# A decoder layer's gated recurrence: dots and decays in 4 by 4 quads, and the solve's terms and errors in PSUM

**Trace summary.** One profiled execution on the slowest core, in us unless ns is written; L12 is line 12 of the kernel. 1 busy time (PEld: TensorE's weight loads), 2 busy tenths in 40 slices (PEclk: granted clock), 3 DMA queues, 4 the chain that ended last, 5 costly groups with the idle time before them and its releaser, 6 DMA issues.

```text
span 764.0 us, 12315 instructions; the slowest of 8 cores (758.3 to 764.0 us)
## 1 busy us (share of the span) xinstructions
PE 630.1 (82%) x3740; PEld 421.2 (55%) x3744; DVE 548.6 (72%) x1534; ACT 329.9 (43%) x863; POOL 380.0 (50%) x926
## 2 busy tenths in 40 slices
PE   3899868888888888888888885978677699889997
PEld 0333447666776766777667774336355344655333
DVE  6598287999899999999999998544659515574111
ACT  0667613544455445454454441432551475162211
POOL 6022177788788988889888895005007070200000
PEclk9899988998999999999999997898867889899999
DMA  3122500000000000000000000515200000353520
GB/s 86 41 62 67 134 1 1 2 0 1 2 1 1 2 1 2 1 1 2 1 1 2 1 1 1 144 50 187 69 1 1 2 11 2 111 199 124 172 77 8
DMA packets 12641, 30.05 MB, mean 39 GB/s; under 512 B 2544, under 2 KB 9328, under 8 KB 10272
## 3 DMA queue, kind: packets, MB, share of 16 engines
q1 hardware_dynamic: 12576, 29.26, 12.3%
HBM read 29.13 MB, written 0.13 MB: 38 GB/s over the span
## 4 chain that ended last, share of the span: by engine, by line
PE 35%; DVE 20%; POOL 20%; issue 10%; ACT 4%; POOLq 0%; DVEq 0%; ACTq 0%
POOL scratch L463 6%; DVE scratch L1689 5%; PE PS L1554 4%; PE PS L1123 4%; PE PS L1133 3%; PE PS L1442 2%; DVE scratch L1929 2%; PE PS L1298 2%; PE PS L1533 2%; PE PS L1144 2%; PE PS L1487 2%; PE PS L1344 1%; DVE scratch L1677 1%; PE PS L1430 1%; POOL scratch L611 1%
## 5 line engine op out<-in xcount | busy, mean ns | idle before, releaser
L1689 DVE TENSOR_TENSOR scratch<-scratch 128x96 f32<-128x96 f32 (+2 forms) x320 | 132.4, 431 | 4.5 <-POOL scratch L618 0.6
L1123 PE MATMUL PS<-scratch 128*128 128x128 f32 x512 | 72.3, 295 | 3.1 <-DVE scratch L1683 2.3
L1123 PEld LDWEIGHTS PS<-scratch 128*128 128x128 f32 x512 | 70.3, 213 | 5.3 <-issue 2.5
L810 ACT ACTIVATE scratch<-PS 128x128 f32<-128x128 f32 x126 | 28.3, 275 | 96.8 <-PE PS L1157 96.8
L1072 PE MATMUL PS<-xT,scratch 128*128 128x512 f32 x128 | 60.7, 622 | 3.5 <-ACT betaT L754 2.1
L463 POOL TENSOR_TENSOR scratch<-scratch,A 128x192 f32<-128x192 f32 (+2 forms) x90 | 61.2, 680 | 4.7
L1144 PE MATMUL PS<-scratch 128*128 128x72 f32 x252 | 41.7, 288 | 21.6 <-ACT scratch L810 21.6
L1661 DVE SCALAR_TENSOR_TENSOR scratch<-PS,cw,scratch 128x511 f32<-128x511 f32 (+2 forms) x72 | 48.5, 742 | 13.9 <-ACT scratch L774 13.6
L1144 PEld LDWEIGHTS PS<-scratch 128*128 128x128 f32 x252 | 34.2, 197 | 35.4 <-issue 35.4
L1157 PE MATMUL PS<-ident,scratch 128*128 128x128 f32 x126 | 27.1, 298 | 30.8 <-DVE scratch L1747 30.8
L1133 PE MATMUL PS<-scratch 128*128 128x128 f32 x256 | 46.4, 338 | 6.4 <-POOL scratch L602 6.4
(11 more groups left out here) (281 smaller groups left out, 1615.1 us busy)
## 6 DMA issues: line engine op xcount, KB each, us to landing
scratch<-w_gate_up SPq DMA_DIRECT2D x10, 1024.0 KB, 9.6
scratch<-w_qkva SPq DMA_DIRECT2D x32, 128.0 KB, 2.2
kept<-w_gate_up SPq DMA_DIRECT2D x4, 1024.0 KB, 7.2
scratch<-w_down SPq DMA_DIRECT2D x10, 128.0 KB, 8.1
kept<-w_o SPq DMA_DIRECT2D x1, 1024.0 KB, 10.0
kept<-slots SPq DMA_DIRECT2D x1, 1024.0 KB, 5.1
KQ<-w_gate_up SPq DMA_DIRECT2D x1, 1024.0 KB, 6.1
VO<-w_gate_up SPq DMA_DIRECT2D x1, 1024.0 KB, 4.9
```

The costliest lines, as they stand in the source:

```text
L1123: ins = nc.tensor.matmul(PS[:, DOT_FIRST[m % 2], s * 2 * NP * C:(s + 1) * 2 * NP * C].rearrange("p (a t) -> p a t", t=C), pick[:, s, :], o ...
L1689: return nc.vector.tensor_tensor(out=out, in0=N[m % 3][:, s0:s0 + HALF, y, :, t0:t1].rearrange("p s n t -> p n t s"), in1=err.unsqueeze(2) ...
```

**Timings so far.**

| What | Value |
|---|---|
| Time, median of 3 (lowest to highest) | 767.94 us (766.36 to 767.97) |
| Span of the profiled execution, slowest core | 764.0 us |
| Spans of the eight cores | 758.3 to 764.0 us |
| Busy over the span: TensorE, VectorE, ScalarE, GpSimd | 82%, 72%, 43%, 50% |
| From 180 to 440 us, inside the recurrence: TensorE, VectorE, ScalarE, GpSimd | 220.9, 243.1, 124.0, 216.0 of 260 us |
| Granted TensorE clock from 180 to 440 us | 0.93 |

**Computes.**

```python
err = jnp.einsum('bhvk,bhk->bhv', S, kt) - vt
Sn = at[..., None] * S - bt[..., None, None] * err[..., None] * kt[:, :, None, :]
ot = jnp.einsum('bhvk,bhk->bhv', Sn, qt)
```

**Patch.** The dots, the decays and their product are laid out as four quads of four target by four source tokens, the source innermost (three quads are used). The decays inside a half are worked out row by row, the quad between the halves as an outer product. The ends (prefixes and suffixes) are copied by ScalarE. Terms, errors and the effects times the prefixes are kept in PSUM, and the two turned-error tiles share one bank and one copy. The core of the diff:

```diff
+        DEC = cut(2 * NP * NB * BQ).rearrange("p (u n b c) -> p u n b c", u=2, n=NP, b=NB)
+        PREF = cut(NP * NB * C)
...
-        X = cut(NP * C * (HALF + 1)).rearrange("p (n t c) -> p n t c", n=NP, t=C)
-        Y = cut(NP * HALF * (HALF + 1)).rearrange("p (n t c) -> p n t c", n=NP, t=HALF)
-        ERR = cut(2 * NP * C).rearrange("p (u n t) -> p u n t", u=2, n=NP)
-        EFK = cut(NP * C).rearrange("p (n t) -> p n t", n=NP)
+        DOTS = 2 * NP * BQ
+        n_mem = cut(3 * DOTS)
+        N = [n_mem[:, DOTS * i:DOTS * (i + 1)].rearrange("p (y n c) -> p y n c", y=2, n=NP) for i in range(3)]
+        TERMS = NP * HALF * (HALF + 1)
+        X = PS[:, SOLVE_BANK, 0:2 * TERMS].rearrange("p (f n t c) -> p f n t c", f=2, n=NP, t=HALF)
+        ERR = PS[:, SOLVE_BANK, 2 * TERMS:2 * TERMS + NP * C].rearrange("p (n t) -> p n t", n=NP)
...
-        def decays_from(o, d):
-            n = ROW * (C - d)
-            return DEC[:, o % 2, :, d - 1:d - 1 + n].rearrange("p b (s c) -> p b s c", c=ROW)[:, :, :, 0:C * NP:C]
-        def work_out_decays(eng, me, o, distances):
-            for d in distances:
-                me.settle()
-                me.did(eng.tensor_tensor(out=decay_diag(o % 2, d), in0=decays_from(o, d), in1=chunk_rows(A, o)[:, :, d:C],
-                                         op=ALU.mult))
-        def decay_ends(eng, me, o):
-            u = o % 2
+        def half_decays(u):
+            return DEC[:, u].rearrange("p n b (q c) -> p (n b q) c", c=2 * QUAD)[:, :, 0:QUAD].rearrange(
+                "p (n k) (t s) -> p n k t s", n=NP, s=HALF)
+        def work_out_decays(eng, me, o, part):
+            D, K = half_decays(o % 2), 2 * NB
+            a = A[:, :, o * CH:(o + 1) * CH].rearrange("p n (k t) -> p n k t", t=HALF)
+            if part == 0:
+                for t in range(1, HALF):
+                    me.settle()
+                    me.did(eng.tensor_tensor(out=D[:, :, :, t, 0:t], in0=D[:, :, :, t - 1, 0:t],
+                                             in1=a[:, :, :, t].unsqueeze(3).to_broadcast([P, NP, K, t]), op=ALU.mult))
+                return
+            blocks = DEC[:, o % 2].rearrange("p n b c -> p (n b) c")
+            prefix = PREF.rearrange("p (b f t) -> p b f t", f=2, t=HALF)
             me.settle()
-            rect = DEC[:, u, :, 0:BLK].rearrange("p b (s n t) -> p b s n t", s=C, n=NP)
-            eng.tensor_copy(Suf[:, u], rect[:, :, :, :, C - 1].rearrange("p b s n -> p b n s")).then_inc(decays_ready, 1)
-            eng.tensor_tensor(out=Pre[:, u, :, :, 1:C + 1], in0=rect[:, :, 0],
-                              in1=chunk_rows(A, o)[:, :, 0].unsqueeze(3).to_broadcast([P, NB, NP, C]),
+            wait(eng, decay_ends_kept, o)
+            me.link(eng.tensor_tensor(out=PREF.rearrange("p (n k t) -> p n k t", n=NP, t=HALF), in0=D[:, :, :, :, 0],
+                                      in1=a[:, :, :, 0].unsqueeze(3).to_broadcast([P, NP, K, HALF]), op=ALU.mult))
+            me.link(eng.tensor_tensor(out=blocks[:, :, QUAD:2 * QUAD].rearrange("p b (t s) -> p b t s", s=HALF),
+                                      in0=blocks[:, :, QUAD - HALF:QUAD].unsqueeze(2).to_broadcast([P, NP * NB, HALF, HALF]),
+                                      in1=prefix[:, :, 1].unsqueeze(3).to_broadcast([P, NP * NB, HALF, HALF]), op=ALU.mult))
+            eng.tensor_tensor(out=prefix[:, :, 1], in0=prefix[:, :, 1],
+                              in1=prefix[:, :, 0, HALF - 1:HALF].to_broadcast([P, NP * NB, HALF]),
                               op=ALU.mult).then_inc(decays_ready, 1)
...
-                for g in range(GN):
-                    wait(act, errors_turned_ready, GN * m + g + 1)
-                    wait(act, effects_ready, m)
-                    wait(act, state_change_ready, 2 * (m // NB - 1))
-                    nc.scalar.activation(WT[:, m // NB % 2, g], PS[:, W_BANK + g, 0:P], ACT.Copy).then_inc(errors_turned_kept, 1)
+                wait(act, errors_turned_ready, m + 1)
+                wait(act, effects_ready, m)
+                wait(act, state_change_ready, 2 * (m // NB - 1))
+                nc.scalar.activation(WT[:, m // NB % 2].rearrange("p g v -> p (g v)"), PS[:, W_BANK, 0:GN * P],
+                                     ACT.Copy).then_inc(errors_turned_kept, 1)
...
+            def decay_ends(o):
+                u = o % 2
+                wait(act, decays_ready, o + 1)
                 wait(act, errors_ready, NB * (o - 1))
-                nc.scalar.activation(decay_diag(o % 2, 1), A[:, :, o * CH:(o + 1) * CH].rearrange("p n (b t) -> p b t n", b=NB)[:, :, 1:C],
-                                     ACT.Copy).then_inc(one_step_decays_ready, 1)
+                wait(act, errors_rescaled, (NB - 1) * (o - 1))
+                nc.scalar.activation(Pre[:, u, :, :, 1:C + 1].rearrange("p n b t -> p (n b) t"),
+                                     PREF.rearrange("p (b t) -> p b t", t=C), ACT.Copy)
+                nc.scalar.activation(Suf[:, u].rearrange("p n b (f s) -> p (n b) f s", f=2),
+                                     DEC[:, u].rearrange("p n b c -> p (n b) c")[:, :, QUAD:3 * QUAD].rearrange(
+                                         "p b (f c) -> p b f c", f=2)[:, :, :, QUAD - HALF:QUAD],
+                                     ACT.Copy).then_inc(decay_ends_kept, 1)
...
-                        PS[:, DOT_FIRST[m % 2], s * 2 * NP * C:(s + 1) * 2 * NP * C].rearrange("p (a t) -> p a t", t=C),
+                        PS[:, DOT_FIRST[m % 2], :].rearrange("p (a t s) -> p a t s", t=C, s=HALF)[:, :, :, s],
...
+                wait(pe, errors_turned_kept, m)
+                eff = PS[:, W_BANK, EFF_AT:EFF_AT + 2 * NP * (C + 1)].rearrange("p (y n t) -> p y n t", y=2, n=NP)
                 for g in range(GN):
-                    wait(pe, errors_turned_kept, GN * (m - 1) + g + 1)
-                    ins = nc.tensor.matmul(
-                        PS[:, EFF_BANK, EFF_AT + g * 2 * HG * (C + 1):EFF_AT + (g + 1) * 2 * HG * (C + 1)].rearrange("p (a t) -> p a t", t=C + 1),
-                        WT[:, o % 2, g], GM[:, o % 2, g, :, :, c0:c0 + C + 1].rearrange("p y h t -> p (y h) t"),
-                        start=True, stop=True)
+                    ins = nc.tensor.matmul(eff[:, :, HG * g:HG * (g + 1)], WT[:, o % 2, g], GM[:, o % 2, g, :, :, c0:c0 + C + 1],
+                                           start=True, stop=True)
...
-                D = decay_rect(u, i)
-                nc.vector.tensor_tensor(
-                    out=N[m % 3][:, 0:HALF].rearrange("p s y n t -> p s y (n t)"),
-                    in0=PS[:, DOT_FIRST[m % 2], :].rearrange("p (s y j) -> p s y j", s=HALF, y=2),
-                    in1=D[:, 0:HALF].rearrange("p s n t -> p s (n t)").unsqueeze(2).to_broadcast([P, HALF, 2, NP * C]), op=ALU.mult)
-                second = PS[:, DOT_SECOND, :].rearrange("p (s y n b t) -> p s y n b t", s=HALF, y=2, n=NP, b=2)
-                for y in range(2):
-                    ins = nc.vector.tensor_tensor(out=N[m % 3][:, HALF:C, y, :, HALF:C], in0=second[:, :, y, :, b],
-                                                  in1=D[:, HALF:C, :, HALF:C], op=ALU.mult)
-                ins.then_inc(decayed_dots_ready, 1)
+                dve.wait_ge(decays_ready, m // NB + 1)
+                D = DEC[:, u, :, i].unsqueeze(1)
+                nc.vector.tensor_tensor(out=N[m % 3][:, :, :, 0:2 * QUAD],
+                                        in0=PS[:, DOT_FIRST[m % 2], :].rearrange("p (y n c) -> p y n c", y=2, n=NP),
+                                        in1=D[:, :, :, 0:2 * QUAD].to_broadcast([P, 2, NP, 2 * QUAD]), op=ALU.mult)
+                nc.vector.tensor_tensor(out=N[m % 3][:, :, :, 2 * QUAD:3 * QUAD],
+                                        in0=PS[:, DOT_SECOND, b * 2 * NP * QUAD:(b + 1) * 2 * NP * QUAD].rearrange(
+                                            "p (y n c) -> p y n c", y=2, n=NP),
+                                        in1=D[:, :, :, 2 * QUAD:3 * QUAD].to_broadcast([P, 2, NP, QUAD]),
+                                        op=ALU.mult).then_inc(decayed_dots_ready, 1)
             def by_errors(out, m, s0, y, t0, t1, err):
+                from_half = N[m % 3][:, y, :, s0 // HALF * 2 * QUAD:].rearrange("p n (t s) -> p n t s", s=HALF)
                 return nc.vector.tensor_tensor(
-                    out=out, in0=N[m % 3][:, s0:s0 + HALF, y, :, t0:t1].rearrange("p s n t -> p n t s"),
+                    out=out, in0=from_half[:, :, t0 - s0:t1 - s0],
                     in1=err.unsqueeze(2).to_broadcast([P, NP, t1 - t0, HALF]), op=ALU.mult)
...
-                eff = PS[:, EFF_BANK, EFF_AT:EFF_AT + 2 * NP * (C + 1)].rearrange("p (g y h t) -> p g y h t", g=GN, y=2, h=HG)
-                pre = Pre[:, o % 2, i].rearrange("p (g h) t -> p g h t", g=GN)
+                eff = PS[:, W_BANK, EFF_AT:EFF_AT + 2 * NP * (C + 1)].rearrange("p (y n t) -> p y n t", y=2, n=NP)
+                pre = Pre[:, o % 2, :, i]
```

(34 more changed lines are left out.)

**Forecast.** The prediction took a loop through VectorE, GpSimd and TensorE, 23.96 us a group, as the bound; 1.5 + 0.7 + 0.7 - 0.2 = 2.7 us a group, times 15, saves 40 us: 728 us, range 706 to 752.

**Outcome.** Run time went down by 4.0%.

The changed kernel takes 737.78 us (median of four runs, 737.24 to 737.82) against 767.96 us before in the same comparison; the ratio is 0.9596, with a 95% interval of 0.9575 to 0.9617. That is 30.2 us less. The profiled execution has a span of 735.9 us on its slowest core, and 732.5 to 735.9 over the cores.

What follows compares the result with a forecast made beforehand.

Steps and rivals of the forecast that it cites:

- The bound is a loop through VectorE, GpSimd and TensorE, and only relief of several engines counts: Recurrence, four-block group: 23.96 us chain through three engines; time saved on VectorE alone would run into GpSimd; the change relieves both.
- The dots take 4.1 us on the chain: TensorE's dots in the group's chain, from 282.89 us: about 4.1 us, holding back the turned errors.
- GpSimd's decay work becomes 1.5 us a group shorter: GpSimd's decays, each group: eight instructions of 5.7 us become six of perhaps 4.2 us with gaps, 1.5 us less.
- VectorE's products gain 0.1 us each because one operand lies in PSUM: VectorE's block solve: five products by errors, right side and written errors save about 0.1 us each, 0.7 us a block.
- Products that leave scratch (VectorE's buffers in SBUF) shorten GpSimd's own work, by 0.7 us a group: GpSimd's own work in the recurrence: shorter once VectorE's products leave scratch, an estimated 0.7 us a group.
- The joined copy costs 0.2 us: Turned errors, before the effects: one 256-column copy that waits for both transposes costs an estimated 0.2 us.
- The sum, 2.7 us a group: Recurrence, each group: 1.5 + 0.7 + 0.7 - 0.2 = 2.7 us saved, times 15 groups = 40 us.
- the limit of anything larger: TensorE in the recurrence, busy 221 of 260 us: limits any gain larger than the summed 40 us.

**Why the prediction was nearly right, and which steps of it missed.**

The forecast was 728 us, within 706 to 752; the kernel took 737.78. The direction and the range held, and the gain was 30 us where 40 were forecast. Its sum came nearer than its reasons, and that is in part luck: the shorter path, which was all that it summed, took 14.1 us from the loop, and gains that it had not summed, 10.4 us by the clock and 4.3 ahead of the loop, made up for the rest. By the path alone, an estimate from these numbers, the kernel would have taken about 754 us, outside the range.

The main cause of the gain is in the loop of the recurrence, from the first eviction of a block's effects to the last, which went from 372.4 to 347.9 us. It has two halves. First, TensorE's clock. In the kernel before, the granted clock fell to 0.50 (1.2 GHz) in the third block of most groups of four, just as TensorE's products of keys with keys and queries (the dots) for the blocks to come were due; they took 4.1 us instead of 2.9. Holding the clock with four idle products a group, and changing nothing else in the kernel before, shortened the loop by 10.4 us, to 362.0. Second, a path that is shorter at full clock: 23.15 us a group before, 22.19 after, 14.1 us of the loop. Another 4.3 us came from an earlier start of the loop. Three clears on GpSimd had held up VectorE there; with them put back into the changed kernel the loop began 3.3 us later and the kernel took 742.69 us. Where the other 1 us comes from stays open.

Two parts of the change were also run by themselves: the PSUM part (terms, errors and effects in PSUM, one copy of the turned errors) on the kernel before, and the layout part (quads, decays row by row, ends on ScalarE) as the changed kernel with terms and errors back in scratch. Step by step:

- *The bound is a loop through VectorE, GpSimd and TensorE, and only relief of several engines counts.* That held: the PSUM part alone left the loop at 374.4 us, the layout part alone at 369.6, and both gave 347.9. Much of that gap is the clock, which fell in 13 or 14 of 15 groups with the layout alone. With idle products that held it, the layout alone gave 353.3 us, against 362.0 for the kernel before with the same products.
- *The dots take 4.1 us on the chain.* This step failed: it took as fixed a length that was the clock's. The granted clock of the recurrence, 0.93, was in the table and was read as a mean; a window on the dots shows 0.50 there. Ahead of them TensorE had waited 3.97 - 2.40 = 1.57 us before (for VectorE's errors, for the copies and for GpSimd's mask), and 2.91 - 1.97 = 0.94 us after. What tips the clock in one group and not in the next was not settled: in the changed kernel's profile the one group where it fell had waited 0.96 us, like its neighbours.
- *GpSimd's decay work becomes 1.5 us a group shorter.* Right in size: the eight instructions took 5.44 us by their means and the six take 3.96. GpSimd has left the chain, but by itself that was not worth 1.5 us: with these instructions and the new layout alone, groups took 23.9 us as before while the clock fell, and 22.5 to 23.1 with the clock held.
- *VectorE's products gain 0.1 us each because one operand lies in PSUM.* The size is about right: 381 to 296 ns for 128 elements, and a block's solve from 4.15 to 3.28 us, 0.87 where 0.7 was put. The reason holds for a part only. With PSUM alone the product of 128 took 391 ns; with the layout alone 332, and the one of 256 elements 424 in place of 611. The solve took 3.71 us with the one and 3.59 with the other. The two durations that the prediction compared, 381 against 280 ns, differed in the step between elements as well as in the operand's place: in the old layout a product read its source tokens 512 bytes apart, in the new one four lie side by side. The Trainium skill, SBUF — State Buffer, under Door 1: The DMA port swizzle, says that SBUF, where scratch lies, has lines of 16 bytes and that each access that crosses to a new line pays a penalty. The trace agrees that the step costs: 599 against 415 ns for the same product with its errors in PSUM.
- *Products that leave scratch (VectorE's buffers in SBUF) shorten GpSimd's own work, by 0.7 us a group.* Right in direction, and too small: with the PSUM part alone GpSimd's first inverse product fell from 365 to 268 ns, and its busy time in a group from 20.03 to 17.53 us. In the other direction, with the layout alone the 96-element product took 433 ns, from 324 to 934, and with both parts 257, from 250 to 264. The Trainium skill, SBUF — State Buffer, under Who interferes with whom, says that a VectorE instruction with two inputs in SBUF contends with a GpSimd one that reads there, and one with a single such input, outside the modes that take two ports, does not. These numbers agree. It is a reason why the layout gives more with the PSUM part.
- *The joined copy costs 0.2 us.* Right for one block: TensorE's wait ahead of the effects went from 0.35 to 0.57 us. But it stands on TensorE's queue in all four blocks of a group, and was counted once.
- *The sum, 2.7 us a group.* This step failed too. The savings of the engines were at least as large as put (VectorE 0.87 us a block, GpSimd's busy time 20.03 to 16.64 us in a group), but they were added up as if the chain would go on through these two engines. At full clock a group became 0.96 us shorter, and 23.96 - 22.19 = 1.77 us where the clock had fallen before. The prediction named TensorE as the limit of anything larger; it was the limit below that already. Its share of the chain that ended last went from 35% to 58%, and with three of four of the second dots' products left out the group shrank by 0.60 us more, to 21.59, and then VectorE stood in the way again.
- *The start was left out of the sum.* The clears were in the whole diff, and the trace of before had two normalizations of VectorE beside them that took 5.3 us together, where the last of the four takes 0.40.

**What to carry to other kernels.**

Before a term goes into a sum, look at the granted clock in exactly that stretch: a slow stretch of products behind one with waits may be the clock, and shortening what goes ahead then gives back more, or less, than the durations say. When two instructions are compared to price an operand's place, take two with the same step between elements. If two engines hinder each other, the parts of a change can be worth little alone; test them at the same clock. Savings of two engines add up only as long as the chain still runs through both.

**What the runs showed of the hardware that was not expected.**

- Four idle products a group made the loop 10.4 us shorter. The Trainium skill, TensorE: Matmul & The Clock Gate, under HAM oscillation — how this bites in real kernels, describes a kernel whose products start at the low clock after each wait for a transfer. The trace agrees in part: 0.50 in the dots of 12 of 15 groups on the slowest core, after waits for other engines, and 1.00 in the other three.
- The fall hits equal groups unequally: in the changed kernel with GpSimd's mask of the gram worked out three times, groups of 22.53 us lie beside groups of 24.0.
- VectorE's normalization of 256 elements, 0.40 us when undisturbed, was held through several clears of GpSimd that followed each other: two took 4.92 us with three clears of 1024 elements there and 1.21 without.
- Dots written to PSUM with every fourth element cost TensorE nothing that shows: eight of their records at full clock take 1.05 us before and after.
